# Row numbers of a sparse attention layer kept and loaded as int8 in place of bf16

## The edit

The row numbers are held as int8 everywhere behind the transposition: in `code_t` (written by ScalarE from PSUM), in the HBM table `codes`, and in the ring `code_rows`, which takes half as many bytes of `inv_degree` as before. The comparison that makes `ohT` reads int8 and writes bf16 as before. Numbers of instructions and of DMA issues stay the same, and so do all waits.

```diff
@@ gnn
+    i8 = mybir.dt.int8
...
-        code_t = oh_b[:, 0, 0:3, :].rearrange("p s n -> p (s n)")
+        code_t = oh_b[:, 0, 0:3, :].rearrange("p s n -> p (s n)").bitcast(i8)
         code_parts = [(lo, min(lo + P, NT)) for lo in range(0, NT, P)]
-        code_rows = inv_degree[:, :].bitcast(bf16).rearrange("p (s n) -> p s n", s=NROW)
+        code_rows = inv_degree[:, 0:NROW * GE // 4].bitcast(i8).rearrange("p (s n) -> p s n", s=NROW)
...
@@ kernel
-    args.append(nc.dram_tensor("codes", (NT, P), _mybir.dt.bfloat16).ap())
+    args.append(nc.dram_tensor("codes", (NT, P), _mybir.dt.int8).ap())
```

## What the kernel has to compute

```python
q = (z @ Wq + bq).reshape(L, H, D)          # L, C, H, E = 1024, 512, 8, 32768; D = 64
k = (z @ Wk + bk).reshape(L, H, D)
v = (z @ Wv + bv).reshape(L, H, D)
scores = einsum('ehd,ehd->eh', q[row], k[col]) * scale + bias
m = segment_max(scores, row, num_segments=L)
p = exp(scores - m[row])
ssum = segment_sum(p, row, num_segments=L)
alpha = p / ssum[row]
out = segment_sum(alpha[:, :, None] * v[col], row, num_segments=L)
return out.reshape(L, C) @ Wo + bo
```

## Where the time went without the edit

| | before |
|---|---|
| time, median of 3 runs | 1477.86 us (1475.6 to 1478.76) |
| profiled execution, its own time | 1479.08 us |
| its span in the trace | 1477.2 us |
| PE busy in the span | 1262.5 us (85%) |
| DVE (VectorE) busy | 1032.4 us (70%) |
| ACT (ScalarE) busy | 736.0 us (50%) |
| POOL (GpSimd) busy | 670.1 us (45%) |
| moved by DMA | 207.77 MB |

### Its profile

One profiled execution on the slowest core, in us unless ns is written; L12 is line 12 of the kernel. 1 busy time (PEld: TensorE's weight loads), 2 busy tenths in 40 slices (PEclk: granted clock), 3 DMA queues, 4 the chain that ended last, 5 costly groups with the idle time before them and its releaser, 6 DMA issues.

```text
span 1477.2 us, 20075 instructions
## 1 busy us (share of the span) xinstructions
PE 1262.5 (85%) x4723; PEld 684.2 (46%) x4723; DVE 1032.4 (70%) x1733; ACT 736.0 (50%) x2492; POOL 670.1 (45%) x737
## 2 busy tenths in 40 slices
PE   2699666644477899999999999899999999998997
PEld 1445222211132466666666666644444444444443
DVE  7625799955689999999999999859321145115066
ACT  2204566544555699999999999922100100101010
POOL 2777777777130688878888888300000000000030
PEclk7799799987799999999999999999999999999999
DMA  9712000000030799999999999740101002000001
GB/s 323 229 66 104 7 13 13 7 8 8 8 132 1 263 339 322 356 337 336 335 350 350 334 349 343 264 154 29 57 0 57 0 0 72 0 0 0 0 15 43
DMA packets 92900, 207.77 MB, mean 141 GB/s; under 512 B 28042, under 2 KB 37386, under 8 KB 92554
## 3 DMA queue, kind: packets, MB, share of 16 engines
q0 software_dynamic: 49088, 151.41, 28.3%
q1 hardware_dynamic: 43722, 55.34, 12.3%
HBM read 191.24 MB, written 15.45 MB: 140 GB/s over the span
## 4 chain that ended last, share of the span: by engine, by line
PE 47%; DVE 18%; POOL 17%; issue 12%; ACT 2%; DMA 1%; SPq 1%; DVEq 1%; POOLq 0%; ACTq 0%
POOL records L435 17%; PE ps L1410 11%; PE ps L1340 7%; DVE score L913 6%; PE ps L1319 6%; PE ps L1385 4%; PE ps L1425 4%; PE ps L1423 4%; PE ps L1399 4%; DVE PR L908 3%; PE ps L1374 2%; PE ps L1437 2%; PE ps L1435 2%; DVE ACC L929 2%; DVE PV L936 1%
## 5 line engine op out<-in xcount | busy, mean ns | idle before, releaser
L435 POOL DMA_INDIRECT records<-PV,row_i x256 | 266.1, 1040 | 106.9 <-issue 106.6
L495 POOL TENSOR_TENSOR Xw<-Xw,VECw 128x512 f32<-128x512 f32 x8 | 11.4, 1457 | 480.8 <-PE ps L1425 480.8
L1319 PE MATMUL ps<-W,ohT 128*128 x852 | 198.8, 384 | 22.5 <-DVE PR L908 16.9
L456 POOL DMA_INDIRECT KV<-kv_table,dst_i x140 | 136.7, 977 | 77.2 <-PE ps L1302 37.8
L1410 PE MATMUL ps<-CT,Xw 128*128 128x512 f32 x384 | 168.2, 600 | 2.3 <-DVE Xw L792 2.3
L913 DVE TENSOR_REDUCE score<-PR 128x32 f32<-128x2048 f32 x71 | 161.5, 2275 | 0.0
L1319 PEld LDWEIGHTS ps<-W,ohT 128*128 128x128 bf16 x852 | 83.4, 98 | 109.3 <-issue 31.9
L509 ACT ACTIVATE std<-var_e 128x1 f32<-128x1 f32 (+2 forms) x35 | 7.1, 204 | 253.5 <-DVE var_e L770 253.5
L570 ACT ACTIVATE TR<-iota_c,recs 128x128 bf16<-128x128 int16 x284 | 90.7, 390 | 79.6 <-DMA recs<-records 61.9
L1269 PE MATMUL ps<-W,oh_b 128*128 128x512 bf16 x280 | 71.9, 403 | 64.0 <-DVE W L876 64.0
L1410 PEld LDWEIGHTS ps<-CT,Xw 128*128 128x128 f32 x384 | 74.0, 193 | 95.6 <-issue 92.3
(11 more groups left out here) (237 smaller groups left out, 2357.4 us busy)
## 6 DMA issues: line engine op xcount, KB each, us to landing
inv_degree<-codes SPq DMA_DIRECT2D x71, 128.0 KB, 6.3
W<-weights_t SPq DMA_DIRECT2D x6, 1024.0 KB, 6.6
kv_table<-PR SPq DMA_DIRECT2D x8, 516.0 KB, 2.9
Xw<-in_x SPq DMA_DIRECT2D x2, 2048.0 KB, 9.4
records<-PV,row_i POOLq DMA_INDIRECT x256
weights_t<-ACC SPq DMA_DIRECT2D x3, 1024.0 KB, 5.0
weights_t<-KV SPq DMA_DIRECT2D x3, 1024.0 KB, 5.7
KV<-kv_table,dst_i POOLq DMA_INDIRECT x140, 7.1
```

The source lines that it names most:

```text
L435: nc.gpsimd.indirect_dma_start(out=records[:, :], out_offset=bass.IndirectOffsetOnAxis(ap=row_i[:, t:t + 1], axis=0), in_=rec_src[:, t, :] ...
L456: nc.gpsimd.indirect_dma_start(out=kvr[g % NGATHER][:, j, :], out_offset=None, in_=kv_table[:, :], in_offset=bass.IndirectOffsetOnAxis(ap= ...
L1319: last = mm(ps[:, j, :], ohT[:, g % 2, j, :], Qs[:, s, at, :], start=s == 0, stop=s == 2)
```

## On the chip

About level: a run takes 0.41% more time than it did.

The changed kernel took 1484.17 us (median of 5, 1483.42 to 1484.35), the kernel before 1475.82 us in its 5 runs (1475.43 to 1478.76). The ratio is 1.0041, 95% interval 1.0024 to 1.0059: slower by 6 us, with 3.5 to 8.7 us inside the interval. The two medians lie 8.35 us apart, which is inside it too. The profiled execution took 1483.42 us with a span of 1481.6 us.

What follows compares the result with a forecast made beforehand. VectorE was taken to set the loop's pace, with ScalarE just beside it. The longer comparison, 0.136 us more a group over some 70 groups, added 9.5 us to the kernel's time, giving 1487 us, with a range of 1478 to 1503 us.

Steps and rivals of the forecast that it cites:

- VectorE sets the pace, and added time is paid: In the loop over 71 groups, VectorE, busy 59.36 of 60 us, sets the pace; added time is paid once per group.
- The mode of the comparison: In the one-hot comparison, int8 loses the mode of about 4 columns a cycle: 351 ns becomes about 487 ns, 0.136 us more.
- The load: Halving the row-number loads, 128 KB a group and 9.3 MB in all, lies off the path, being issued groups ahead.
- The rival: DMA traffic paces the loop; 4.65 MB less gives 13.5 us back, about 1464 us; chance of faster by over 0.2%: 0.08.
- The sum: In the loop, 0.136 us more a group, with some 70 groups on the path, adds 9.5 us.
- Time taken would bring little: In the loop, ScalarE, busy 59.53 of 60 us, stands just beside VectorE, so time taken from VectorE brings little.

## Review

### Why the prediction was right, and where it was not

**The cause.** The kernel became slower because one VectorE instruction a group did. With int8 as its source the comparison that makes the one-hot matrix takes 483 ns in place of 351 ns for 512 columns, in a loop of 71 groups in which VectorE has next to nothing to wait for. With the int8 table and its 64 KB loads kept, and only the comparison made to read two-byte elements (a ramp in place of the row numbers), the kernel took 1478.15 us against 1478.08 us of the kernel before on that chip. With the int8 comparison kept and the loads doubled to 128 KB it took 1485.11 us against 1484.98 us of the changed kernel. The width of the elements that the comparison reads carries the loss. The smaller traffic neither costs nor gives back anything that these intervals, of 1.5 to 3 us to either side, would show.

**The forecast.** 1487 us was expected (1478 to 1503), slower at 0.78; 1484.17 us was measured. The forecast added 9.5 us to 1477.86 us, the kernel's median then; in all 5 runs that median is 1475.82 us. The added time came out as 6 us by the ratio and 8.35 us by the medians, so the forecast of the change was high by 1 to 3.5 us.

**VectorE sets the pace, and added time is paid.** Right. It was read from 59.36 busy us in 60 and from the waits of TensorE and ScalarE for VectorE's products and scores, 11.7 and 2.2 us between 560 and 900 us. With a second int8 comparison in each group the kernel took 1517.98 us, and the loop grew by 0.42 to 0.44 us a group, for an instruction that holds the engine for 0.39 us before the next one starts.

**The mode of the comparison.** That an int8 source would halve the rate of the comparison was right in size: 487 ns expected, 483 ns measured. The 487 came from the slope between two widths (351 ns for 512 columns, 487 ns for 1024, so 136 ns for 512 columns more), doubled. The int8 comparison ran at one width alone, so that it is the slope that doubled, and not a fixed part that grew, is inferred from the size. That one-byte elements, and not integers, lose the fast mode held too: with int16 row numbers the comparison took 356 ns and the kernel 1477.0 us. The Trainium skill, "VectorE: DVE Perf Modes", section "What auto-detection actually checks", says the engine reaches four elements a cycle when every tensor is 16 bits wide with unit step and both the single source and the destination lie in SBUF, with outermost dimensions that are even or equal, and two a cycle by placement and dimensions alone. The trace agrees with that rule: 351, 352 and 356 ns for bf16 and int16, 483 ns for int8.

**The load.** That halving the load of row numbers brings nothing was right. The rival, a loop paced by its DMA at 343 GB/s and a busy share of 0.98, fell: with two-byte comparisons and half the load the share was 0.93 and the time the same (ratio 0.9996, 0.9981 to 1.0011). The busy share of 0.98 did not mean that anyone waited; the wait list had no DMA in it.

**The sum.** This is where the prediction was too high: it took 0.136 us in full on each of 70 groups, 9.5 us. The loop grew by 6.8 us in one pair of traces, 8.2 us against another profiled execution of the changed kernel, and the ratio says 6 us. Between 684 and 855 us the step went from (854.3 - 683.9) / 26 = 6.554 us to (855.8 - 682.0) / 26 = 6.685 us, 0.131 us more, which is the comparison in full. Up to 677 us it went from (677.2 - 492.1) / 28 = 6.611 us to (675.2 - 488.2) / 28 = 6.679 us, only 0.068 us more, and over the last 15 steps from (953.0 - 854.3) / 15 = 6.580 us to (955.9 - 855.8) / 15 = 6.673 us, 0.093 us more. In the first stretch another VectorE instruction became shorter, the product of values and probabilities of every second group. The rows by shape between 493 and 677 us, of the kernel before and then of the changed one:

```profile
L936 DVE TENSOR_TENSOR PV<-Xw,prob 128x390 f32<-128x390 f32 x7 | 4.9, 702 | 0.0
L936 DVE TENSOR_TENSOR PV<-KV,prob 128x390 f32<-128x390 f32 x7 | 4.9, 701 | 0.0
L936 DVE TENSOR_TENSOR TR<-KV,prob 128x390 f32<-128x390 f32 x7 | 4.0, 568 | 0.0
```

```profile
L937 DVE TENSOR_TENSOR PV<-KV,prob 128x390 f32<-128x390 f32 x7 | 4.1, 587 | 0.0
L937 DVE TENSOR_TENSOR PV<-Xw,prob 128x390 f32<-128x390 f32 x7 | 4.1, 583 | 0.0
L937 DVE TENSOR_TENSOR TR<-KV,prob 128x390 f32<-128x390 f32 x7 | 3.9, 558 | 0.0
```

Fourteen products went from 0.70 to 0.585 us, 1.6 us in all, or 0.058 us a group on average over the 28 groups: nearly the 0.063 us that this stretch lacks. Among these kernels it goes with the comparison's length and not with the traffic. With two-byte comparisons and int8 loads these products took 716 and 713 ns, and with the int8 comparison and doubled loads 592 and 601 ns. In the second profile of the changed kernel they took 582 and 581 ns, and its loop is 1.4 us longer than in the first for a reason of its own, one wait of VectorE for TensorE in this stretch:

```profile
DVE ACC L930 <- PE ps L1341: 1.3, 1, 1.3
```

So the step of the prediction that failed is the count of the cost, not the cost: the comparison's own price of 0.13 us a group was right; that the rest of VectorE's work would keep its length was wrong. Why the products were long in the kernel before was not tested.

**Time taken would bring little.** That ScalarE stands so close behind VectorE that time taken from VectorE brings little was too strong, though the forecast did not rest on it. With the comparison cut to 32 of 512 columns the kernel took 0.9934 of the time of the kernel before (0.9915 to 0.9953), 7 to 12.6 us less, where 2 to 5 us were expected; its loop was 6.2 us shorter. ScalarE's limit showed only at 6.49 us a step, against 6.584 us on average before.

### What to carry to other kernels

Before narrowing a type to save traffic, look at which engine has no idle time in that stretch and at the width at which its instructions read the data: here 4.65 MB less of DMA were worth nothing, and 0.13 us more in one instruction a group cost 6 us. If the smaller type must be kept in memory, price its first reader by the slope between two widths of the same operation in the trace: here that gave 487 ns, and 483 ns was measured. To tell whether a loss comes from bytes moved or from elements computed, make the two kernels that have one change each; here they settled it in one comparison.

### What the runs showed of the hardware that was not expected

An instruction that the change does not touch can take 555 or 700 ns in the same loop. In the kernel before, a value product that began at 603.85 us, just behind the start of GpSimd's selector operations, took 0.72 us, and one at 709.71 us, with none of them beside it, took 0.56 us:

```profile
603.77 1.28 POOL L465 TENSOR_SCALAR W<-TR,recs 128x128 f32<-128x128 f32 x2
603.85 0.72 DVE L936 TENSOR_TENSOR PV<-Xw,prob 128x390 f32<-128x390 f32 x1
...
610.24 1.28 POOL L465 TENSOR_SCALAR W<-TR,recs 128x128 f32<-128x128 f32 x2
610.48 0.57 DVE L936 TENSOR_TENSOR TR<-VECw,prob 128x390 f32<-128x390 f32 x1
...
709.71 0.56 DVE L936 TENSOR_TENSOR PV<-Xw,prob 128x390 f32<-128x390 f32 x1
```

The product at 610.48 us lay beside the same GpSimd operations and took 0.57 us, so being beside them is not enough. It is needed, though, in every trace here: of the 568 value products of the eight traces, the 278 with no GpSimd selector operation beside them took 548 to 562 ns, and all 117 that took over 600 ns were among the 290 with one beside them. What sets the long ones apart among those 290 stays open. What is shown is the size: in the first 28 groups shorter products took 1.6 us away, beside the 6.8 us by which the loop grew, and in the run with a second comparison the long ones fell on the other half of the groups.
